# First FFN to attention: earlier weight loads, projections among the last down matmuls, one evacuation moved, two sets of tiles elsewhere

## The edit

The attention's weights are fetched in pieces: the keys' when stage 7 of chunk 15 has used its gate columns, the queries' after the up products of stage 7, the second keys' in two halves after stages 11 and 15, the output's at the end as before. The x1 rows of attention chunk 1 are asked for at stage 9 of the last round. The eight turns start at stage 0 of the last round instead of stage 4. Key and query projections of step 0 follow the down (1, 1), those of step 1 the down (1, 4). For that the t2 = 0 downs of chunk 15 go to banks 0 and 1, and the t2 = 1 downs wait for chunk 14's evacuation alone. That evacuation (chunk 14, t2 = 1) moves from stage 1 to stage 7 of the last round; that of chunk 15, t2 = 1 into attention step 1. The tiles OA and TQ[1], TQ[2] lie elsewhere, and the waits of the first three steps name narrower events. ScalarE's second-key activation of step 0 moves into step 1.

```diff
+FIRST_TURN = [(0, 2), (2, 3), (3, 3), (3, 3), (3, 4), (4, 5), (5, 6), (6, 7), (7, 8)] + [(8, 8)] * 7
+FIRST_PROJ = {(1, 1): 0, (1, 4): 1}
...
-    OA = [at(f"oa{i}", [128, AT + 1], F32, O_WD + 24 * KB + i * 2080) for i in range(3)]
+    OA = [at(f"oa{i}", [128, AT + 1], F32, O_XR + 16416 + i * 2080) for i in range(3)]
...
-    TQ = [at(f"tqa{i}", [128, AT + 1], F32, O_XR + i * 2080) for i in range(3)]
+    TQ = [at(f"tqa{i}", [128, AT + 1], F32, a) for i, a in enumerate((O_XR, O_AQ1, O_XR + 4096))]
...
+    def down_bank(c, t2):
+
+        return 0 if c == NC - 1 and t2 == 0 else 4
+
+    def first_tq(q, s):
+
+        if s == 1:
+            q.wait_ge(t_up, (0, NC - 1, NP - 1))
+        else:
+            q.wait_ge(d_st[s // 2], (0, NC - 1, s // 2))
+            q.wait_ge(v_small, ("ystat", NC - 1, s // 2, 1))
...
+                if c == NC and p == 9:
+                    sync_xt(1)
             sync_evacs(0, c, "rest")
 
         units = attn_units()
         for s in range(NA * 8 + 1):
             c, dc = divmod(s, 8)
             if c < NA:
-                if dc == 0 and c + 1 < NA:
+                if dc == 0 and 0 < c < NA - 1:
...
+            b = down_bank(c, t2)
             if pr == 0:
-                if t2 == 1:
+                if b == 0:
+                    T.wait_ge(v_gate, (0, c, NP - 1))
+                elif c == NC - 1:
+                    T.wait_ge(v_evac, (0, c - 1, 1, 1))
...
+                            if c == NC and (t2, pr) in FIRST_PROJ:
+                                project(0, FIRST_PROJ[t2, pr], 0)
+                                project(0, FIRST_PROJ[t2, pr], 1)
...
-                    if f == 0 and c == NC and 4 <= p < 12:
-                        turn(0, p - 4)
+                    if f == 0 and c == NC:
+                        for dc in range(*FIRST_TURN[p]):
+                            turn(0, dc)
...
+            w, off = ((wk_t, 1), (wq_t, 1), (wk2_t, 0))[wi]
+            if s >= 2:
+                T.wait_ge((s_k, s_q, s_k2)[wi], s - 2)
+            elif wi == 0:
+                T.wait_ge(v_evac, (0, NC - 1, 0, s))
+            elif wi == 1:
+                T.wait_ge(v_h, (0, NC - 1, NP - 2 + s))
+            else:
+                T.wait_ge(v_evac, (0, NC - 1, 1, s))
+            T.wait_ge(d_w[4 if wi == 2 and dc >= 4 else wi], 0)
+            T.wait_ge(s_bank6, ("xnt", c, 7))
+            if wi == 2:
...
-                project(c, dc)
+                for wi in range(3):
+                    if s >= 2 or wi == 2:
+                        project(c, dc, wi)
...
                             s2_copy(f, c - 1)
-                        if f == 0 and step["old"]:
+                        if f == 0 and step["old"] and c < NC:
                             evac(f, *step["old"])
+                    if f == 0 and c == NC and p == 7:
+                        evac(0, NC - 2, 1)
...
-                if f == 0:
-                    for t2 in plans[f][c, "rest"]["evac"]:
-                        evac(f, c - 1, t2)
...
-                    V.wait_ge(t_down, (0, NC - 1, 1, NP - 1))
+                    V.wait_ge(t_down, (0, NC - 1, 1, 3 + r))
...
-                    V.wait_ge(t_down, (0, NC - 1, 1, NP - 1))
-                    forms_saved(V)
+                    V.wait_ge(s_round, (0, NC - 1, NP - 1))
+                    V.wait_ge(v_tq, (0, NC - 1, NP - 1))
...
+                if s < 2:
+                    V.wait_ge(t_down, (0, NC - 1, 1, NP - 1))
...
+            if s == 1:
+                evac(0, NC - 1, 1)
...
-                S.wait_ge(t_down, (0, NC - 1, 1, NP - 1))
+                S.wait_ge(t_down, (0, NC - 1, 1, r))
...
-                for i in range(2):
-                    S.wait_ge(d_st[i], (0, NC - 1, i))
+                first_tq(S, s)
...
-                evac_proj(s)
+                evac_k(s)
+                evac_q(s)
+                if s == 1:
+                    evac_k2(0)
+                if s > 0:
+                    evac_k2(s)
...
+        G.wait_ge(d_keep[0], 0)
+        G.wait_ge(d_keep[1], 0)
+        G.wait_ge(t_gate, (0, NC - 1, 7))
+        w_load(0, 0, D, 0)
+        G.wait_ge(t_up, (0, NC - 1, 7))
+        w_load(1, 0, D, 1)
+        G.wait_ge(t_gate, (0, NC - 1, 11))
+        w_load(2, 0, D // 2, 2)
         G.wait_ge(t_gate, (0, NC - 1, NP - 1))
-        G.wait_ge(d_keep[0], 0)
-        w_load(0)
+        w_load(2, D // 2, D, 4)
         G.wait_ge(t_up, (0, NC - 1, NP - 1))
-        G.wait_ge(d_keep[1], 0)
-        w_load(1)
-        w_load(2)
-        w_load(3)
+        w_load(3, 0, D, 3)
         col(0)
         for s in range(NA * 8 + 1):
             c, dc = divmod(s, 8)
...
```

More of the change, by code:

```diff
@@ L233, in emit @@
     d_keep = [sig(f"d_keep{i}", 16) for i in range(2)]
-    d_w = [sig(f"d_w{i}", 16) for i in range(4)]
+    d_w = [sig(f"d_w{i}", 16) for i in range(5)]
     d_xt = [sig(f"d_xt{i}", 16) for i in range(4)]
@@ L276, in emit @@
     o += 8192
+    O_AQ1 = o - 4096
     cgb = [at(f"cgb{i}", [128, CT], F32, o + i * 1024) for i in range(2)]
@@ L773, in down @@
             sl = ring(0, c, pr)
+            b = down_bank(c, t2)
             if pr == 0:
-                if t2 == 1:
+                if b == 0:
+                    T.wait_ge(v_gate, (0, c, NP - 1))
+                elif c == NC - 1:
+                    T.wait_ge(v_evac, (0, c - 1, 1, 1))
+                elif t2 == 1:
                     T.wait_ge(v_evac, (0, c, 0, 1))
@@ L783, in down @@
                 for hf in range(2):
-                    mm = te.matmul(out=bank(4 + hf), lhsT=hq[sl][:, i2, t2 * 128:(t2 + 1) * 128],
+                    mm = te.matmul(out=bank(b + hf), lhsT=hq[sl][:, i2, t2 * 128:(t2 + 1) * 128],
                                    rhs=WD[:, 2 * pr + i2, hf * 512:(hf + 1) * 512],
@@ L875, in turn, with project @@
             T.then_inc(tp, t_turn, (c, dc))
-        def project(c, dc):
+        def project(c, dc, wi):
             s = c * 8 + dc
             b = s % 2
[L880 to L896, removed]
+            w, off = ((wk_t, 1), (wq_t, 1), (wk2_t, 0))[wi]
[10 more added lines that the diff above has]
+            if wi == 2:
+                T.wait_ge(g_col, c)
+            for kc in range(8):
+                mm = te.matmul(out=bank(2 * wi + b), lhsT=w[:, kc, dc * 128:(dc + 1) * 128],
+                               rhs=XNT[c % 2][:, kc, off:off + AT], start=(kc == 0), stop=(kc == 7))
+            T.then_inc(mm, t_proj, (c, dc, wi))
         def out_proj(c, u, b):
@@ L1079, in gate_mul @@
                 V.wait_ge(t_proj, (NA - 1, 7, 2))
+                V.wait_ge(g_oac, NA * 8 - 1)
             V.then_inc(ve.tensor_tensor(out=pp[b][:, :, :], in0=two(bank(k)),
@@ L1165, in evac @@
                 V.wait_ge(d_xr[t2], (f, c))
-                V.then_inc(ve.scalar_tensor_tensor(out=xr[t2][:, hf * 512:(hf + 1) * 512], in0=bank(4 + hf),
+                V.then_inc(ve.scalar_tensor_tensor(out=xr[t2][:, hf * 512:(hf + 1) * 512], in0=bank(down_bank(c, t2) + hf),
                                                    scalar=cdv[c % 2][:, t2:t2 + 1],
@@ L1372, in mix @@
                     V.wait_ge(t_out, (c - 2, 7))
+                elif c == 0:
+                    forms_saved(V)
                 V.then_inc(ve.scalar_tensor_tensor(out=OB[c % 2][:, dc, :], in0=EB[e][:, :], scalar=K2SCALE / 4.0,
@@ L1504, in prep @@
                     S.wait_ge(t_up, (f, c - 2, NP - 1))
+                elif f == 1 and c == 1:
+                    S.wait_ge(v_mix, (NA * 8 - 1, "q2"))
+                    S.wait_ge(g_tqc, NA * 8 - 1)
                 S.then_inc(se.copy(out=aq[c % 2][:, :, t2 * 128:(t2 + 1) * 128],
@@ L1583, in turn, with evac_k @@
             S.then_inc(se.copy(out=XNT[c % 2][:, dc, 1:AT + 1], in_=bank(6)), s_bank6, ("xnt", c, dc))
-        def evac_proj(s):
+        def evac_k(s):
             c, dc = divmod(s, 8)
@@ L1592, in evac_proj, with evac_q @@
             else:
-                S.wait_ge(t_down, (0, NC - 1, 1, NP - 1))
+                S.wait_ge(t_down, (0, NC - 1, 1, r))
             S.then_inc(se.activation(out=KB_[r][:, :], in_=bank(b), func=AF.Exp, bias=bsb[:, 8 + dc:9 + dc]), s_k, s)
+        def evac_q(s):
+            c, dc = divmod(s, 8)
+            r, b = s % 3, s % 2
             S.wait_ge(t_proj, (c, dc, 1))
@@ L1599, in evac_proj, with evac_k2 @@
             else:
-                for i in range(2):
-                    S.wait_ge(d_st[i], (0, NC - 1, i))
+                first_tq(S, s)
             S.then_inc(se.activation(out=TQ[r][:, 1:AT + 1], in_=bank(2 + b), func=AF.Tanh, scale=0.5,
                                      bias=bsb[:, dc:dc + 1]), s_q, s)
+        def evac_k2(s):
+            c, dc = divmod(s, 8)
+            r, b = s % 3, s % 2
             S.wait_ge(t_proj, (c, dc, 2))
@@ L1606, in evac_proj @@
                 S.wait_ge(g_s2c, s - 3)
+            else:
+                S.wait_ge(t_down, (0, NC - 1, 1, 6 + r))
             S.then_inc(se.activation(out=K2[r][:, :], in_=bank(4 + b), func=AF.Tanh, scale=0.5 * K2SCALE,
```

(12 more changed lines are left out.)

## What the kernel has to compute

```python
def _bitlinear(x, w):
    return jnp.einsum('bsi,oi->bso', _act_quant(x), _weight_quant(w))
def ffn(x):                                   # hidden 1024, inner 4096
    gate = jax.nn.silu(_bitlinear(x, w_gate))
    return _bitlinear(gate * _bitlinear(x, w_up), w_down)
def attn(x):
    V = x
    K = jnp.exp(_linear(x, Wk1, bk1))
    K_cum = jnp.cumsum(K, axis=1) + 1e-06
    S = jnp.cumsum(K * V, axis=1) / K_cum
    Q = jax.nn.sigmoid(_linear(x, Wq1, bq1))
    O_ar = S * Q
    E = jnp.concatenate([zero, V[:, 1:, :] - O_ar[:, :-1, :]], axis=1)
    K2 = _ma_k_activation(_linear(shifted_x, Wk2, bk2))
    S2 = jnp.cumsum(K2 * E, axis=1)
    Q2 = shift(_ma_q_activation(Q))
    return _linear(O_ar + S2 * Q2, Wproj, bproj)
x = x + 0.5 * ffn(_layernorm(x))
x = x + attn(_layernorm(x))
x = x + 0.5 * ffn(_layernorm(x))
```

## Baseline

| what | us |
|---|---|
| median of 3 runs | 3653.81 |
| profiled execution, its own time | 3649.84 |
| its span, slowest core | 3648.8 |
| spans of the eight cores | 3633.0 to 3648.8 |
| PE busy | 3232.1 (89%) |
| DVE busy | 2626.0 (72%) |
| ACT busy | 1825.2 (50%) |
| POOL busy | 837.9 (23%) |
| DMA traffic | 370.04 MB, mean 101 GB/s |

### One profiled run, no edit

How to read it: one execution, slowest core, us unless ns; L and a number is a source line. 1 busy time by engine, 2 the same in 40 slices (tenths; PEclk the granted TensorE clock), 3 DMA queues, 4 the chain that set the end, 5 groups by cost and what they waited for, 6 DMA issues and landing times.

```text
span 3648.8 us, 62800 instructions; the slowest of 8 cores (3633.0 to 3648.8 us)
## 1 busy us (share of the span) xinstructions
PE 3232.1 (89%) x23302; PEld 2269.5 (62%) x23302; DVE 2626.0 (72%) x4693; ACT 1825.2 (50%) x2508; POOL 837.9 (23%) x1370
## 2 busy tenths in 40 slices
PE   0077999999999999987898894999999999999997
PEld 0054777777777777763343341777777777777774
DVE  2266777777776667756999996577777777777775
ACT  3787344444444444446888883344444444444442
POOL 0000111111110000002444442033334333333332
PEclk9998999999999999999999997999999999999999
DMA  6684211111111111134222223334444444444445
GB/s 207 219 261 161 75 49 43 43 43 43 48 43 36 36 36 47 44 71 89 99 81 81 88 86 104 116 96 129 133 136 125 126 127 127 134 125 127 135 123 163
DMA packets 125468, 370.04 MB, mean 101 GB/s; under 512 B 14577, under 2 KB 22769, under 8 KB 124914
## 3 DMA queue, kind: packets, MB, share of 16 engines
q1 hardware_dynamic: 118450, 352.38, 29.6%
q0 software_dynamic: 6720, 13.64, 1.9%
HBM read 308.30 MB, written 66.06 MB: 103 GB/s over the span
## 4 chain that ended last, share of the span: by engine, by line
PE 72%; DVE 11%; ACT 7%; DMA 4%; issue 4%; SPq 2%; DVEq 0%; POOL 0%; ACTq 0%; POOLq 0%
PE ps L768 21%; PE ps L753 20%; PE ps L784 12%; PE ps L818 10%; PE ps L894 5%; PE ps L914 2%; SPq L468 1%; DMA stg<-wut 1%; DVE hring L1114 1%; PE ps L873 1%; DMA xrb<-x1s 1%; DVE tq L1157 1%; ACT stg L1465 1%; DVE kk L1362 1%; DMA stg<-wdt 1%
## 5 line engine op out<-in xcount | busy, mean ns | idle before, releaser
L753 PE MATMUL ps<-aq,wg 128*128 128x256 bf16 x8192 | 989.8, 275 | 47.6 <-DVE pp L1080 31.6
L768 PE MATMUL ps<-aq,wu 128*128 128x256 bf16 x8192 | 981.2, 273 | 17.0 <-DVE hring L1114 14.0
L753 PEld LDWEIGHTS ps<-aq,wg 128*128 128x128 fp8e4 x8192 | 803.0, 99 | 223.7 <-issue 61.4
L768 PEld LDWEIGHTS ps<-aq,wu 128*128 128x128 fp8e4 x8192 | 801.4, 98 | 118.7 <-issue 24.1
L1531 ACT ACTIVATE pp<-pp 128x512 f32<-128x512 f32 x512 | 321.4, 628 | 912.3 <-DVE pp L1080 910.9
L1080 DVE TENSOR_TENSOR pp<-ps,cgb 128x512 f32<-128x512 f32 x512 | 350.6, 685 | 430.9 <-PE ps L753 428.9
L784 PE MATMUL ps<-wd,hring 128*128 128x512 fp8e4 x2048 | 478.3, 381 | 17.8 <-ACT wd L1468 9.0
L1114 DVE TENSOR_TENSOR hring<-ps,pp 128x512 f32<-128x512 f32 x512 | 351.1, 686 | 163.5 <-PE ps L768 101.5
L1540 ACT ACTIVATE pp<-hring 128x512 f32<-128x512 f32 x512 | 322.4, 630 | 285.0 <-DVE hring L1114 285.0
L818 PE MATMUL ps<-wdf,hring 128*128 128x512 fp8e4 x1792 | 430.6, 382 | 15.2 <-DVE xr L1218 10.6
L1536 ACT CAST hring<-tq 128x512 bf16<-128x512 int32 x512 | 312.1, 618 | 212.8 <-DVE tq L1157 212.8
(11 more groups left out here) (147 smaller groups left out, 3370.3 us busy)
## 6 DMA issues: line engine op xcount, KB each, us to landing
wdf<-wdf SPq DMA_DIRECT2D x128, 512.0 KB, 3.7
wdf<-wdf SPq DMA_DIRECT2D x128, 384.0 KB, 3.3
stg<-wut SPq DMA_DIRECT2D x20, 1024.0 KB, 11.0
xp<-x SPq DMA_DIRECT2D x32, 512.0 KB, 3.2
stg<-wgt SPq DMA_DIRECT2D x16, 1024.0 KB, 18.0
stg<-wdt SPq DMA_DIRECT2D x16, 1024.0 KB, 20.5
xr<-x SPq DMA_DIRECT2D x32, 512.0 KB, 4.3
x1s<-xr SPq DMA_DIRECT2D x32, 512.0 KB, 2.8
```

Of the source, the lines that this page charges most:

```text
L753: mm = te.matmul(out=ps[:, k, t2 * CT:(t2 + 1) * CT], lhsT=WG[:, ic, i0:i0 + 128], rhs=aq[c % 2][:, ic, :], start=(ic == 0), stop=(ic == 7))
L768: mm = te.matmul(out=ps[:, 2 + k, t2 * CT:(t2 + 1) * CT], lhsT=WU[:, ic, i0:i0 + 128], rhs=aq[c % 2][:, ic, :], start=(ic == 0), stop=(ic ...
```

## Measured

Change in run time: -0.43%.

The changed kernel takes 3640.04 us, the median of 6 runs (3638.59 to 3643.67), against 3654.61 us of the kernel before in as many; the ratio is 0.9957, with a 95% interval of 0.9943 to 0.9971, so 11 to 21 us were gained. On the chip of the experiments some runs of every kernel, the one before too, lay far above the rest; ratios leave these out, and the lowest time is given beside the median of all.

A forecast was written before the change was run, and what follows sets the result against it. TensorE bounds the FFN chunks, VectorE the attention. Downs some 3 us earlier plus projections moved into VectorE's idle time were to gain 12.5 us, with ScalarE perhaps taking 1 or 2 back: 3642 us, range 3635 to 3651.

The forecast's parts named there:

- VectorE sets the pace of the attention, so an earlier start reaches the end: In the attention VectorE, busy 114.34 of 120 us, is the limit; the attention keeps its pace, so the 12.5 us gain lasts.
- The downs start 3 to 4 us earlier, and the evacuation then costs a stall of 3.5 us: End of the FFN: chunk 14's evacuation moves behind quantization 11; downs start earlier, then TensorE stalls about 3.5 us before quantization 12.
- The first half of the downs was to end near 1643: Chunk 15's downs: despite the stall, the first half ends near 1643, some 3 us earlier.
- Four projections among the second downs let VectorE work in its idle time: FFN end: 7 us of projections move; downs end near 1664, not 1662; VectorE does first products and scans early, subtracting after 1669.7.
- Weights fetched earlier leave the queues freer: DMA queues near 1640, at the passage to the attention: earlier weight fetches leave them freer; no size given.
- The way to a slower kernel: SyncE's order at the attention's start: loads and stores behind chunk 14's late store; first query activation past 1680, about 3662 us; slower: 0.06.

## Looking back

### Why the prediction was right in sum, and what it left out

The prediction was 3642 us, from a gain of 12.5 us; the kernel takes 3640.04, and the ratio to before is 0.9957 (0.9943 to 0.9971).

**Main cause.** In the kernel before the start of the attention was held up by DMA, and the early fetch of the weights freed it. Before, 8 MB of weights were in flight from the last gate product until some 64 us later, and three things shared the DMA engines with them: the stores of x1, for which ScalarE's first query activation waits because its tile lies in the room that is being stored (6.24 us of waiting), the x1 loads that it waits for next (1.43 us), and the residual loads. VectorE then sat idle for 8.17 us until the reciprocal came. The last weight load and ScalarE's two waits, in the kernel before:

```profile
wub<-wpt POOLq DMA_DIRECT2D x1, 2048.0 KB, 64.0
...
1672.37 0.69 ACT L1602 ACTIVATE tqa<-ps,sm 128x512 f32<-128x512 f32 x1 [6.24 <-DMA x1s<-xr]
...
1675.07 1.24 ACT L1564 ACTIVATE xt<-xt,sm 128x1024 f32<-128x1024 f32 x1 [1.43 <-DMA xt<-x1s]
```

With early weights as the only edit of the kernel before, the stretch from the last up product to the first subtraction fell from 69.9 to 62.8 us, 7.1 of the 13.0 us that the whole change took off it (69.9 to 56.9). The chain of waits of before names the link; among the longest pieces of the chain of after over the same time there is no DMA:

```profile
1662.43 1.42 DVE xr L1166 x2
1664.33 10.71 DMA xt<-x1s
1675.09 1.24 issue
1676.33 1.28 ACT L1614
```

**VectorE sets the pace of the attention, so an earlier start reaches the end.** Right. From the first subtraction to the last attention tile it is 605.5 us before and 606.6 after.

**The downs start 3 to 4 us earlier, and the evacuation then costs a stall of 3.5 us.** The start was right: 1623.55 instead of 1627.21. The stall is 1.9 us in two pieces, so this term was sized nearly twice too large. The first half of the downs was to end near 1643, some 3 us earlier, and it did: VectorE evacuates it from 1643.32, before from 1646.36 (the first row is the kernel before, the second the changed one).

```profile
1646.36 1.41 DVE L1166 SCALAR_TENSOR_TENSOR xr<-ps,sm,xr 128x512 f32<-128x512 f32 x2 [5.01 <-PE ps L784]
...
1643.32 1.41 DVE L1199 SCALAR_TENSOR_TENSOR xr<-ps,sm,xr 128x512 f32<-128x512 f32 x2 [2.91 <-PE ps L810]
```

The terms as forecast do not add up to that, as 3 to 4 us less 3.5 leave next to nothing. Besides the shorter stall, one turn fewer among these downs and less slow TensorE time on this core (the first sixteen with their turns) gave back some 1.5 us; that the end came out right was in part luck. With the evacuation put back at stage 1 and all else kept the stretch grew by 2.0 us, to 58.9. Early turns, banks and the late evacuation together, without the rest, are worth 4.1 us.

The clock: before, the first eight downs came after 7.45 us of idle time and took 3.57 us, where eight later ones take 1.89; the granted clock was 0.74 over 1620 to 1640. After, with three turns in the gap and 1.77 us idle ahead, they took 3.19 us at 0.91 over the same stretch: still a start at the lower level, 1.2 GHz, then a rise to 2.4. The 3.19 are those of the slowest core; on five of the other cores they took 3.57 us, as on all eight before. The Trainium skill, "TensorE: Matmul & The Clock Gate" (section "What's actually happening"), says that a recently idle array runs at half the clock until it has been busy for a while; the trace agrees, by 3.57 and 3.19 against 1.89 us.

**Four projections among the second downs let VectorE work in its idle time, and this was the second term of the gain.** The mechanism is there: the first product comes at 1650.18, amid the downs, all downs end at 1664 as predicted, and the first subtraction comes at 1669.62 where 1669.7 was forecast. But this was the step that failed as an account of the gain: of the forecast 12.5 us it was to bring all that the 3 us of earlier downs did not, some 9. With the projections and the evacuation that depends on them put back, and the rest kept, the stretch grew by only 1.3 us, to 58.3, and the kernel took 3642.34 us at the median. The 7 us of projections that leave the downs' way end the downs 6.6 us sooner (44.3 instead of 50.9 us after the last up product), and that pays for nearly all that VectorE then has to do later.

**"Weights fetched earlier leave the queues freer."** True, and given no price; at 7.1 us it was the largest term. The end point came out right because the forecast followed the timeline of the new order, with DMA landing in time, and compared it with a timeline of before in which the DMA waits were contained. A number that is right as a difference of two timelines says nothing on which edit made it. To that extent its closeness is luck: with the weights fetched late the same reordering took 3652.51 us at the median, a ratio to before of 1.0006 (0.9972 to 1.0041), and next to nothing was gained.

**The way to a slower kernel**, SyncE's order with chunk 14's late store ahead of residual, x1 loads and chunk 15's store, was real, but only with late weights. With the weights fetched late and all else as after, the chain is 11.66 us for the residual and 21.21 for the store behind the x1 loads, the first query activation comes at 1673.63 (the prediction had past 1680), and the stretch is 69.0 us: 12.1 of the 13.0 us are gone. This is more than the 7.1 us of the weights alone, because the moved projections with their loads and waits turn from a gain into a loss: the early downs keep their 4.1 us with late weights (69.9 to 65.8), and the projections on top lengthen the stretch by 3.2 us, to 69.0, where with early weights they shorten it by 1.6. With early weights, and the projections put back, the order of SyncE's loads hardly counts: with the x1 loads and the query waits back as before as well as the projections, the stretch was 58.5 us against 58.3.

Whether the 0.2 us between these two is real was not settled; the cores of one run differ by 1.3 us or more.

### What to carry to other kernels

Look at what shares the DMA engines with the loads and stores that a stage's first instructions wait for; a bulk fetch that is itself on no path can be the price of the transition, and fetching it piece by piece as its room falls free costs nothing where the DMA engines stand idle (TensorE stayed at 20.00 of 20 us while the early weights filled them). Before crediting a reordering, take one edit alone on the kernel before and one away from the kernel after: here early weights alone were worth 7.1 us, and their removal from the full change cost 12.1, so the parts do not simply add. A stretch between two marks, read on all cores, resolved 1 to 2 us where the ratio of the times had an interval of 10 us or so. Moving work into the idle time of one engine is worth only what it does not take from another's: 7 us of projections among the downs brought 1.3.

### What the runs showed of the hardware

A store of 512 KB of x1 took 2.8 to 4.4 us to land (medians of three or four) in the kernels with early weights, and 8.3 to 9.0 us with 8 MB of weights in flight from GpSimd's queue; the x1 loads took 6.0 to 8.5 us against 13.9 to 16.3. One store was far slower: with the projections moved and the weights late, the one that SyncE issued behind four x1 loads took 21.21 us. Transfers do not finish in the order of issue: in the kernel before, the store issued near 1664 landed by 1672.4, while the last weight load, issued some 50 us ahead of it, landed 64.0 us after its issue, near 1678. The Trainium skill, "DMA: Bandwidth & Descriptors" (section "Queues, rings and completion order"), has each DMA engine go round between the queues that have work for it, a packet at a time; the traces agree, with 2.8 and 8.3 us for such a store on SyncE's queue beside the bulk on GpSimd's: slowed, not held back behind it.

Three turns in the idle time before the downs did not keep the clock up: the first eight downs took 3.19 to 3.57 us after them on the eight cores, against 1.89 for eight later ones.
